# Expert bias as a matmul inside each expert's sum, slot weights applied where the expert's rows leave PSUM

### What does this kernel compute?

```python
x = L0_attn_x                                   # 4 x 256 x 512
mod = (silu(c) @ wmod)                          # sa, ca, ga, sb, cb, gb, one row per batch
h = layernorm(x) * (1 + ca) + sa
x = x + ga * gelu(h @ (mask * (w1 @ w2.T)).T + b2)
h = layernorm(x) * (1 + cb) + sb
# mixture of experts: 1024 tokens, 32 experts of 512 x 512, the best two for each token
w, idx = top_k(h @ gate_w.T, 2); w = softmax(w)
combine = zeros(T, 32).at[arange(T)[:, None], idx].add(w)
out = sum over e of combine[:, e, None] * (h @ W[e].T + b[e])
x = x + gb * out
```

### Which lines change?

Each expert's sum in PSUM now begins with one more matmul: a 64-row selector (`pick_row`, written by GpSimd for each expert) times the stacked high and low parts of all biases (`b_stack`). The weight of each slot of each expert is computed ahead of the loop by 16 matmuls (`w_slot`), and ScalarE multiplies by it where it takes an expert's sum out of PSUM. The separate bias product, its scaling and its add go. The tail adds the two rows, multiplies by the gain and adds to `xs`, all on VectorE. The ring of output buffers has 5 places instead of 10.

```diff
-Y_RING = 10
-SHARE_STEPS = (1, 6)
+Y_RING = 5
...
+        b_stack = sb("b_stack", [2 * E, D], F32R)
+        pick_of = sb("pick_of", [2 * E, E])
+        pick_row = sb("pick_row", [2 * E, 2, S], F32R)
+        w_slot = sb("w_slot", [S, NCOL])
...
-            a.dma_start(b_exp, bexp).then_inc(bexp_landed, 16)
+            for j in range(2):
+                a.dma_start(b_exp[j * E:(j + 1) * E, :], bexp).then_inc(bexp_landed, 16)
             a.wait_ge(exp_in, 1)
             s.activation(w_tmp[:, 1, :], w_tmp[:, 0, :], ACT.Exp).then_inc(exp_done, 1)
-            for h in range(2):
-                a.wait_ge(share_t_done, h + 1)
-                s.copy(share_t[:, h * 512:(h + 1) * 512], ps_t[0:E, 2 + h, :]).then_inc(share_t_read, 1)
+            a.wait_ge(bexp_landed, 2 * 16)
+            s.copy(b_stack[:], b_exp).then_inc(b_hi_done, 1)
+            a.wait_ge(w_slot_done, 1)
+            s.copy(w_slot[:, 0:E], ps_t[0:S, 1, 0:E]).then_inc(w_slot_read, 1)
...
-                s.copy(ring_y[u % Y_RING], ps_m[0:S, u % 2, :]).then_inc(expert_read, 1)
-
-            def pick_share(i, j):
-
-                a.wait_ge(bias_done, i * PAIR + j + 1)
-                s.copy(share_now[:, j, :], share_t[:, bass.ds(i * (PAIR * P) + j * P, P)]
-                       ).then_inc(share_picked, 1)
+                s.activation(ring_y[u % Y_RING], ps_m[0:S, u % 2, :], ACT.Copy,
+                             scale=w_slot[:, bass.ds(e0 + u, 1)]).then_inc(expert_read, 1)
 
...
-                a.wait_ge(rows_landed[n], 16)
-                s.activation(raw[:, n, D:2 * D], raw[:, n, D:2 * D], ACT.Copy, scale=weight[:, 1, n:n + 1]
-                             ).then_inc(second_ready, 1)
 
...
+            d.tensor_tensor(pick_of[:], ident[0:2 * E, 0:E], ident[0:2 * E, E:2 * E], ALU.add
+                            ).then_inc(pick_of_ready, 1)
...
-            for k, dst in enumerate((share, share_tmp)):
-                link(d.tensor_tensor(dst, hot[:, k], weight[:, k, :].unsqueeze(2).broadcast_to([P, NT, E]),
-                                     ALU.mult))
-            d.tensor_tensor(share, share, share_tmp, ALU.add).then_inc(share_ready, 1)
+            d.tensor_tensor(col_weight, hot[:], weight[:].unsqueeze(3).broadcast_to([P, K, NT, E]), ALU.mult
+                            ).then_inc(col_weight_ready, 1)
...
             rows_lo(0, 0)
+            v.wait_ge(b_hi_done, 1)
+            d.tensor_tensor(b_stack[E:, :], b_exp[E:, :], b_stack[E:, :].bitcast(F32), ALU.subtract
+                            ).then_inc(b_lo_done, 1)
...
-                v.wait_ge(second_ready, n + 1)
                 row = raw[:, n, 0:D]
-                link(d.scalar_tensor_tensor(out=row, in0=row, scalar=weight[:, 0, n:n + 1],
-                                            in1=raw[:, n, D:2 * D], op0=ALU.mult, op1=ALU.add))
-                if n < NT - 1:
-                    d.tensor_tensor(row, row, bc[:, GB, n // PAIR, :], ALU.mult).then_inc(sum_ready, 1)
-                else:
-                    link(d.tensor_tensor(row, row, bc[:, GB, n // PAIR, :], ALU.mult))
-                    v.wait_ge(bias_added, 1 + NT)
-                    d.tensor_tensor(xs[:, n, :], xs[:, n, :], row, ALU.add).then_inc(last_ready, 1)
+                link(d.tensor_tensor(row, row, raw[:, n, D:2 * D], ALU.add))
+                link(d.tensor_tensor(row, row, bc[:, GB, n // PAIR, :], ALU.mult))
+                d.tensor_tensor(xs[:, n, :], xs[:, n, :], row, ALU.add).then_inc(out_ready, 1)
 
...
             p.wait_ge(slots_ready, 1)
+            p.wait_ge(pick_of_ready, 1)
+
+            def pick_bias(e, k):
+                q7.tensor_copy(pick_row[:, k, :], pick_of[:, e].broadcast_to([2 * E, S])
+                               ).then_inc(pick_row_ready, 1)
+
             for e in range(AHEAD):
                 gather(gather_at[:, e:e + 1], e, gathered[e])
 
-            def add_bias(n):
-                p.wait_ge(bias_scaled, PAIR + n + 1)
-                q7.tensor_tensor(xs[:, n, :], xs[:, n, :], bias_row, ALU.add).then_inc(bias_added, 1)
-
-
-            bias_after = {i * RING + u + 2: i * PAIR + j for i in range(TURNS)
-                          for j, u in enumerate(SHARE_STEPS)}
+            for e in range(2):
+                pick_bias(slice(e, e + 1), e)
 
             for e in range(E):
                 ahead = e + AHEAD
                 if ahead < E:
                     if ahead == RING - 1:
-                        p.wait_ge(share_t_done, 2)
+                        p.wait_ge(base_done, 1)
...
                     p.wait_ge(scattered[left % Y_RING], 16 * (left // Y_RING + 1))
                     p.sem_inc(rows_left, 1)
                 p.wait_ge(expert_read, e + 3)
+                if e + 2 < E:
+                    pick_bias(slice(e + 2, e + 3), e % 2)
                 scatter(scatter_at[:, e:e + 1], ring_y[e % Y_RING], scattered[e % Y_RING])
-                if e in bias_after:
-                    add_bias(bias_after[e])
-            add_bias(NT - 2)
...
-            add_bias(NT - 1)
-            p.wait_ge(bias_added, 1 + NT)
-            for n in range(NT - 1):
-                p.wait_ge(sum_ready, n + 1)
-                q7.tensor_tensor(xs[:, n, :], xs[:, n, :], raw[:, n, 0:D], ALU.add).then_inc(out_ready, 1)
...
-            pe.wait_ge(share_ready, 1)
-            for n in range(NT):
-                ins = t_.transpose(ps_t[0:E, 2 + n // 4, (n % 4) * P:(n % 4 + 1) * P], share[:, n, :], ident)
-                if n % 4 == 3:
-                    ins.then_inc(share_t_done, 1)
+            pe.wait_ge(col_weight_ready, 1)
+            for k in range(K):
+                for n in range(NT):
+                    ins = t_.matmul(ps_t[0:S, 1, 0:E], row_hot[k][:, n, :].bitcast(F32), col_weight[:, k, n, :],
+                                    start=(k == 0 and n == 0), stop=(k == K - 1 and n == NT - 1))
+            ins.then_inc(w_slot_done, 1)
...
-
-            def bias(i, j):
-
-                pe.wait_ge(share_picked, i * PAIR + j + 1)
-                pe.wait_ge(bias_scaled, i * PAIR + j + 1)
-                pe.wait_ge(owner_ready, 2)
-                t_.matmul(ps_y[:, j, :], share_now[:, j, :], b_exp,
-                          start=True, stop=True).then_inc(bias_done, 1)
+            pe.wait_ge(b_lo_done, 1)
+            pe.wait_ge(w_slot_read, 1)
+
+            def bias(k, e):
+
+                pe.wait_ge(pick_row_ready, e + 1)
+                t_.matmul(ps_m[0:S, k, :], pick_row[:, k, :], b_stack[:], start=True, stop=False)
...
                 k = u % 2
+                bias(k, e0 + u)
                 for h in range(2):
 
                     pe.wait_ge(lo_ready, e0 * 2 + 2 * (SPLIT + u) + h + 1)
                     product(ps_m[0:S, k, :], lambda c: column_part(ht_hi, k)[:, c, :],
                             lambda c: column_part(ht_lo, k)[:, c, :],
                             lambda c: w_hi[:, k, c, :], lambda c: w_lo[:, k, c, :],
-                            range(2 * h, 2 * h + 2)).then_inc((half_used, expert_done)[h], 1)
+                            range(2 * h, 2 * h + 2), onto=True).then_inc((half_used, expert_done)[h], 1)
 
             with pe.Fori(0, TURNS) as i:
...
                     step(i, u)
-                    if u - 1 in SHARE_STEPS:
-                        bias(i, SHARE_STEPS.index(u - 1))
             for u in range(REST):
                 step(TURNS, u, last=(u == REST - 1))
-            for j in range(PAIR):
-                bias(TURNS, j)
 
```

More of the change, by code:

```diff
@@ L102, in adaln_moe @@
         g = sb("g", [P, 4, D])
-        y_more = sb("y_more", [P, 3, D])
+        b_stack = sb("b_stack", [2 * E, D], F32R)
+        pick_of = sb("pick_of", [2 * E, E])
+        pick_row = sb("pick_row", [2 * E, 2, S], F32R)
+        w_slot = sb("w_slot", [S, NCOL])
         cst = sb("cst", [P, C_ALL])
@@ L140, in adaln_moe @@
             norm[0:S, t, :] for t in range(PAIR)]
-        over_i = y_more[0:E, 0, 0:2 * P].bitcast(I32).rearrange("p (a m) -> p a m", a=2)
-        over = y_more[0:E, 1, 0:P]
+        over_i = norm[0:E, 1, P:3 * P].bitcast(I32).rearrange("p (a m) -> p a m", a=2)
+        over = norm[0:E, 1, 0:P]
         place_f = raw[:, 2, 0:6 * K * NT].rearrange("p (a k n) -> p a k n", a=6, k=K)
@@ L148, in adaln_moe @@
         gather_at, scatter_at = slot_at[:, 0, :], slot_at[:, 1, :]
-        ring_y = [g[0:S, n, :] for n in range(4)] + [act[0:S, t, :] for t in range(PAIR)] + [
-            h2[0:S, 1, :]] + [y_more[0:S, n, :] for n in range(3)]
-        bias_row = h2[:, 0, :]
+        ring_y = [g[0:S, n, :] for n in range(4)] + [h2[0:S, 1, :]]
         row_hot = [h[:, :, :].rearrange("p c m -> p (c m)")[:, 0:NT * S].rearrange("p (n m) -> p n m", m=S)
@@ L161, in adaln_moe @@
         ranked = norm[:, 0, :].rearrange("p (k n e) -> p k n e", k=K, n=NT)
[L162 to L166, removed]
+        col_weight = g[:, 2, :].rearrange("p (k n e) -> p k n e", k=K, n=NT)
+        over_weight = raw[:, 4, 0:K * NT * OVC].rearrange("p (k n m) -> p k n m", k=K, n=NT)
```

(82 more changed lines are left out.)

### What did one profiled run look like?

How to read it: one execution, slowest core, us unless ns; L and a number is a source line. 1 busy time by engine, 2 the same in 40 slices (tenths; PEclk the granted TensorE clock), 3 DMA queues, 4 the chain that set the end, 5 groups by cost and what they waited for, 6 DMA issues and landing times.

```text
span 258.2 us, 3224 instructions
## 1 busy us (share of the span) xinstructions
PE 202.6 (78%) x896; PEld 136.3 (53%) x896; DVE 194.2 (75%) x286; ACT 141.6 (55%) x223; POOL 139.4 (54%) x124
## 2 busy tenths in 40 slices
PE   0499999998768758967999999999999999930000
PEld 0386345365546647845767677676776766710000
DVE  0746567339999996782789889899798997825993
ACT  3501376567452104012979899799898998503410
POOL 0002010341998852137879788788788662662771
PEclk9999999999799555555999999999999999985555
DMA  5999903989416539945598999999998621039932
GB/s 154 399 393 385 382 13 114 424 369 378 185 63 222 185 121 312 406 191 181 173 379 303 381 359 367 345 352 348 362 359 309 251 101 38 21 86 375 376 122 89
DMA packets 19373, 66.96 MB, mean 259 GB/s; under 512 B 3424, under 2 KB 3552, under 8 KB 14624
## 3 DMA queue, kind: packets, MB, share of 16 engines
q1 hardware_dynamic: 15064, 57.29, 60.0%
q0 software_dynamic: 4096, 8.40, 9.8%
q10 hardware_dynamic: 200, 1.12, 1.2%
HBM read 60.47 MB, written 10.52 MB: 275 GB/s over the span
## 4 chain that ended last, share of the span: by engine, by line
PE 61%; DVE 20%; DMA 9%; issue 4%; ACT 2%; SPq 2%; POOLq 0%; DVEq 0%; ACTq 0%
PE ps_m L1094 12%; PE ps_m L1095 12%; PE ps_m L1096 12%; PE ps_m L1105 7%; PE ps_t L1252 5%; DMA raw<-y_rows 4%; DVE h L679 3%; DVE h L677 3%; PE ps_y L1269 2%; DMA raw<-in_w2t 2%; DVE w_lo L610 2%; PE ps_t L1094 2%; DVE stats L618 2%; PE ps_t L1095 2%; PE ps_t L1096 2%
## 5 line engine op out<-in xcount | busy, mean ns | idle before, releaser
L610 DVE TENSOR_TENSOR w_lo<-raw,w_hi 128x1024 fp32r<-128x1024 f32 x56 | 70.6, 1286 | 14.3 <-ACT w_hi L420 14.2
L420 ACT CAST w_hi<-raw 128x1024 fp32r<-128x1024 f32 x56 | 57.0, 1051 | 6.7 <-DMA raw<-in_w 3.2
L1094 PE MATMUL ps_m<-w_hi,ht_hi 128*96 128x512 f32 x128 | 52.4, 409 | 0.0
L1095 PE MATMUL ps_m<-w_lo,ht_hi 128*96 128x512 f32 x128 | 50.6, 395 | 0.0
L1096 PE MATMUL ps_m<-w_hi,ht_lo 128*96 128x512 f32 x128 | 50.6, 395 | 0.0
L964 POOL TENSOR_SCALAR rstd<-mv 128x1 f32<-128x1 f32 (+1 forms) x10 | 5.1, 507 | 42.2 <-DVE mv L619 42.2
L1096 PEld LDWEIGHTS ps_m<-w_hi,ht_lo 128*96 128x96 f32 x128 | 20.9, 163 | 8.9
L1094 PEld LDWEIGHTS ps_m<-w_hi,ht_hi 128*96 128x96 f32 x128 | 21.0, 164 | 6.9
L1095 PEld LDWEIGHTS ps_m<-w_lo,ht_hi 128*96 128x96 f32 x128 | 21.0, 164 | 6.7
L837 DVE TENSOR_TENSOR ht_lo<-ps_t,ht_hi 128x384 fp32r<-128x384 f32 x32 | 17.7, 552 | 7.1 <-ACT ht_hi L531 4.3
L1105 PE MATMUL ps_m<-raw,c_silu 128*4 128x512 f32 x48 | 21.4, 592 | 0.1
(11 more groups left out here) (124 smaller groups left out, 415.1 us busy)
## 6 DMA issues: line engine op xcount, KB each, us to landing
raw<-in_wexp SPq DMA_DIRECT2D x26, 1024.0 KB, 10.0
raw<-in_wmod SPq DMA_DIRECT2D x6, 1024.0 KB, 13.8
bc<-in_wexp SPq DMA_DIRECT2D x6, 1024.0 KB, 10.0
raw<-y_rows SPq DMA_DIRECT2D x8, 512.0 KB, 7.0
bc<-mod_rows SPq DMA_DIRECT2D x3, 1024.0 KB, 6.9
xs<-in_x SPq DMA_DIRECT2D x2, 1024.0 KB, 12.9
h_rows<-h SPq DMA_DIRECT2D x8, 256.0 KB, 2.1
out<-xs SPq DMA_DIRECT2D x8, 256.0 KB, 2.3
```

The source lines that it names most:

```text
L420: s.copy(w_hi[:, u % 2, c, :], slot3(slot)[:, c, :]).then_inc(hi_ready, 1)
L610: d.tensor_tensor(w_lo[:, j % 2, c, :], slot3(slot)[:, c, :], w_hi[:, j % 2, c, :].bitcast(F32), ALU.subtract).then_inc(lo_ready, 1)
L1094: t_.matmul(out_, l_hi(c), r_hi(c), start=(c == 0), stop=False)
L1095: t_.matmul(out_, l_hi(c), r_lo(c), start=False, stop=False)
```

### How fast was the old version?

| What | Value |
|---|---|
| median of three runs | 260.63 us (259.73 to 261.35) |
| profiled execution: its time, its span | 260.11 us, 258.2 us |
| TensorE, VectorE, ScalarE, GpSimd busy | 78%, 75%, 55%, 54% of the span |
| mean granted TensorE clock | 0.868 |
| chain of work that ended last: TensorE, VectorE, DMA | 61%, 20%, 9% |
| scatter of an expert's rows, GpSimd's part (L1011, from `g`) | 14 times, mean 1096 ns |
| add of the bias, GpSimd (L1022) | 8 times, mean 1894 ns |
| add in the tail, GpSimd (L1084) | 7 times, mean 1693 ns |

### What was expected?

TensorE was taken to set the pace in the expert loop. The terms, 260.6 + 0.5 + 5.7 - 2.5 + 0.8, gave 265.1 us; the stated forecast was 264.9 us, range 261.8 to 268.5 us.

### Did it help?

Change in run time: +4.7%.

The changed kernel takes 273.07 us (median of four runs, 272.5 to 273.69) against 260.99 us of the kernel before (259.73 to 261.38): a ratio of 1.0472, 95% interval 1.0427 to 1.0517. It is slower by 12.1 us; 264.9 us were predicted, with 268.5 us as the upper end. The profiled execution has a span of 271.1 us, 12.9 us over the 258.2 us before.

A forecast was written before the change was run, and what follows sets the result against it.

The forecast's parts named there:

- the price of the bias matmul: Expert loop: one more 512-column matmul per expert, priced like its neighbours, 32 x 0.23 = 7.4 us.
- the loop: 32 experts: added matmuls 7.4 us against 6.9 us for six bias products removed with their switching, +0.5 us.
- that edge: Expert loop: about 0.1 us of switching saved with each of the six fp32 bias products of 1.05 us.
- The head: Before the first expert: TensorE waits for its selector until 125.2 us, held 5.4 us; with a low-clock matmul +5.7 us.
- the clock: Start of the expert loop: 0.3 us for one bias matmul at the low clock.
- The tail: After the experts: eight tiles at about 2.1 us against 2.33, ScalarE's scaling (about 0.8 us) off the chain, -2.5 us.
- GpSimd and the ring: Expert loop: 0.8 us allowed for GpSimd's selector copies colliding with VectorE; the prediction names no ring term.
- The way out named in the prediction: Head: selector rows early enough for the first expert to start on time, only the tail counting, about 258.6 us.

### Why was the prediction wrong?

**The main cause: the price of the bias matmul.** The prediction took the new matmul for one more like its neighbours, 0.23 us, 7.4 us in 32 experts, and against the six bias products that go (6.9 us) it called the loop nearly even. This is the step that failed. The matmul costs 0.57 us: 0.40 us itself, and 0.17 us more for the 128-row product behind it, 32 x 0.57 = 18.2 us. The matmul multiplies a 64-row selector by the 64-row stack of biases; the operands of the transposes ahead of it have 96 rows and those of the products behind it 128, and at either edge the weight load hardly runs under the matmul ahead of it. With the selector and the biases padded with zeros to 128 rows, and every wait kept, both matmuls fell to 0.23 us, a step from 3.67 to 3.33 us, and the kernel from 273.07 to 261.55 us. These 11.5 us are nearly the whole loss of 12.1 us; the loop itself gives 10.8 of them (119.6 to 108.8 us).

The trace of the kernel before had a hint, in the chain of work that ended last (start us, us, engine, tile, line):

```profile
130.78 0.48 PE ps_t L1252 x4
...
134.03 0.33 PE ps_t L1252 x4
```

Behind the 32-row bias products (1.05 us) the four transposes took 0.48 us instead of 0.33 us, and the weight load of the first began (130.71 us) only 0.07 us before the bias product ended. The prediction counted about 0.1 us for that edge where it took a product away, and nothing where it put 64 rows between 128.

The Trainium skill, page "TensorEngine Tiling (Array Packing)", section "Tiling Modes", lists row modes of 32, 64 and 128 rows and says that a change of the mode drains TensorE. The traces agree in what can be seen: 0.17 us open at either edge of the 64-row matmul, nothing with 128 rows, and nothing between the 96-row transposes and the 128-row products. Whether the 64-row matmul counts as such a change of mode, and what happens inside the array, is not shown by these runs.

**The head: the mechanism was right, the clock was underrated.** The prediction said that the first selector stands behind nine gathers on GpSimd and would be ready at 125.2 us; it was there at 124.47 us, and TensorE started at 124.60 us, 4.8 us later than before (5.4 were forecast). With the first two selectors written ahead of the gathers it started at 121.60 us, and the kernel took 270.25 us, 2.8 us less. In the chain of that run the 16 slot-weight matmuls and VectorE's split of the biases (0.69 us) stand ahead of the start, 1.8 us later than before; the prediction left both out.

For the clock it allowed 0.3 us, for one matmul. Windows of 4 us of the kernel after, whose columns are the stretch and its length, busy time and count of PE, PEld, DVE, ACT and POOL, granted clock, DMA share and GB/s, with the same stretch of the kernel before behind them:

```profile
122.00:126.00 4.00, 1.44 (x4) 0.84 (x4) 0.56 (x1) 0.48 (x1) 3.33 (x5) 0.50 0.84 277
126.00:130.00 4.00, 4.00 (x10) 2.55 (x10) 0.69 (x1) 1.04 (x1) 0.00 (x0) 0.50 0.37 115
130.00:134.00 4.00, 4.00 (x19) 2.63 (x18) 2.17 (x3) 2.96 (x4) 1.54 (x3) 0.92 0.02 6
```

```profile
122.00:126.00 4.00, 4.00 (x21) 2.89 (x20) 2.17 (x3) 3.38 (x5) 3.09 (x4) 1.00 0.72 273
```

TensorE pauses for 2.6 us ahead of the first bias matmul and stays at 0.50 (1.2 GHz) for the whole first expert; in the kernel before the granted clock was 1.00 from 122 us on, after five products at 0.43 us. The first bias matmul (0.71 us), the product behind it (0.67 us) and eleven products at 0.43 us, against five such products before, make about 1.8 us more than before: 0.31 + 0.27 + 11 x 0.20 - 5 x 0.20. With the selectors early, and so without the pause, about 0.5 us of it came back, and nine products still ran slowed. With early selectors and padded operands the clock came back within the sixth product, nearly as in the kernel before. With padding alone, and the pause, all twelve products of the first expert took 0.43 us. So neither repair alone brings the clock back as early as before; how the two work together is not shown.

**The tail: right way, half the size.** The prediction gave it 2.5 us; it gained 4.8 us. The tile's three operations and the missing ScalarE stage came as forecast (2.06 us a tile; 2.0 and 0.9 us together). The remaining 1.8 us were in no term of the prediction: they are SyncE's closing wait at the end of the program, 2.0 us before and 0.2 us after. With seven of the tail's eight adds put back on GpSimd the kernel took 276.3 us, the tile 2.27 us, and the closing wait was 2.0 us again.

**GpSimd and the ring: no cost.** The 0.8 us set aside for collisions of the selector copies were not needed: a copy takes 0.26 us on average in the changed kernel and 0.40 us with the operands padded, and there a step still takes 3.33 us, TensorE's own work (13 x 0.23 + 0.33 us).

Summed up, forecast against trace: loop +0.5 against +11.0 us (18.2 less about 7.2 for the six products and their edges), head and clock +5.7 against +6.6, tail -2.5 against -4.8, GpSimd +0.8 against 0: +4.5 against +12.8 us. The way was right and the largest term mis-sized; by chance the smaller misses (+0.9, -2.3 and -0.8 us) take 2.2 us off the loop's 10.5 us. The prediction's own terms add up to 265.1 us, 0.2 us over the time that it states.

The way out named in the prediction, selectors early enough and 258.6 us, needs both repairs: with early selectors alone the kernel took 270.25 us, with padding as well 258.47 us, 0.9% under the kernel before (ratio 0.991, 0.9879 to 0.9942). There the loop term came out as forecast (107.1 us against 106.7 us before). That the time lies so near to 258.6 us is luck all the same: the first matmul still started 2.8 us late, and the tail gained 4.8 us instead of 2.5 us.

### What carries over to other kernels?

In this kernel a matmul over fewer rows was not cheaper, and among 96- and 128-row ones it cost more than twice as much as its padded form (0.57 against 0.23 us); where TensorE sets the pace, pad its operands with zero rows and look at whether the weight loads on both sides start inside the work ahead of them. A small input that opens a loop must be written ahead of the prefetches on its engine's queue, and one edit's price is read where rows of the same kind meet (here a 32-row product among 128-row ones), not from the neighbours alone.

### What did the runs show of the hardware that was not expected?

- A 64-row matmul between 96-row transposes and 128-row products costs 0.17 us at either edge at full clock, with loads of 0.16 us; with 128 rows it costs nothing there. Two edges in each of 32 steps are 10.9 us of a 273 us kernel.
- VectorE and GpSimd do not add up in the tail: beside GpSimd's add of 1.64 us, VectorE's multiply grows from 0.69 to 1.63 us, so three operations on VectorE alone (2.06 us a tile) beat two plus one on GpSimd (2.27 us). The Trainium skill, page "SBUF — State Buffer", section "Terms", says that the two engines hold a shared pair of ports exclusively for a whole instruction; with the adds put back on GpSimd, the two end at 259.89 and 260.44 us in one tile, 0.55 us apart, where the multiply alone takes 0.69 us, which agrees with one behind the other. GpSimd's add seems to be held too: the one add that starts while VectorE rests takes 1.26 us.
- Seven adds on GpSimd near the end of the program lengthen SyncE's closing wait from 0.2 to 2.0 us. It was 2.0 us in both kernels that end that way (the kernel before, and the changed kernel with the adds put back) and 0.2 us in the changed kernel and in its three variants with the tail on VectorE alone; why is left open.
